# A recommendation tower on one core: dense weight sum, zeros and several steps of three tiles at other places in the engines' orders

## What was changed

The zeros of `embT` are written by ScalarE near its start, where VectorE wrote them after the last match. The sum `w1d` moves from the match step 6 of VectorE to its match step 8. In match 0, TensorE takes both parts of table rows 0 to 3 first, then both parts of the others. Two of the copies into `pairsT` go from VectorE to ScalarE for each of tiles 0 to 2. The order after the matches is new: layer 2 of tile 2 goes behind the Gram step of tile 3, layer 3 of tile 2 goes to the end, with its output in `wide` (`side layer3`) and `h2` doubled; six filler matmuls before layer 1 of tile 3 go; in tile 1 half of layer 1 goes behind the Gram step of tile 2, and VectorE's copies of tile 2 are split around its ReLU.

```diff
@@ -52,7 +52,8 @@
 PAIR = 2
 PAIR_COLS = PAIR * NV
 FIRST_FILLS, FILLS = 8, 26
-ACT_MOVES = [(s, x) for x in (2, 3) for s in range(4)][2:]
+ACT_MOVES = [(s, x) for x in (2, 3) for s in range(4)]
+SPLIT_TILE, BEFORE_RELU = 2, 4
 DVE_MOVES = [(s, x) for x in range(4) for s in range(4) if (s, x) not in ACT_MOVES]
 QUADRANTS = [(s, x) for x in range(4) for s in range(4)]
 LAST_DVE_MOVES = [QUADRANTS[:6], QUADRANTS[:6]]
@@ -133,7 +134,7 @@
         b1_sb = sb("b1_sb", [P, H1 // P])
         b2_sb = sb("b2_sb", [P, H2 // P])
         h1 = sb("h1", [P, H1 // P, P])
-        h2 = sb("h2", [P, H2 // P, P])
+        h2 = [sb(f"h2_{i}", [P, H2 // P, P]) for i in range(2)]
         y = sb("y", [1, B])
 
         bank = ps("bank", [P, 2, 512])
@@ -180,6 +181,8 @@
         h1_moved = [sem("h1_moved0"), sem("h1_moved1")]
         last_h1_full = sem("last_h1_full")
         last_h1_moved = [sem("last_h1_moved0"), sem("last_h1_moved1")]
+        side_full = sem("side_full")
+        side_moved = sem("side_moved")
         out_done = sem("out_done")
 
 
@@ -192,13 +195,14 @@
             early = early[take:]
         assert not early
         steps += [
-            ("gram", 0, 0), ("gram", 0, 1), ("gram", 1, 0), ("gram", 1, 1), ("fields", 2, 0), ("fields", 2, 1),
-            ("layer1", 0, 0), ("fields", 2, 2), ("layer1", 0, 1), ("fields", 2, 3), ("layer2", 0, 0), ("layer2", 0, 1),
-            ("fields", 2, 4), ("layer1", 1, 0), ("layer1", 1, 1), ("layer3", 0, 0), ("gram", 2, 0), ("gram", 2, 1),
-            ("layer2", 1, 0), ("layer2", 1, 1), ("layer1", 2, 0), ("layer1", 2, 1), ("fields", 3, 0), ("fields", 3, 1),
-            ("layer3", 1, 0), ("fields", 3, 2), ("layer2", 2, 0), ("layer2", 2, 1), ("fields", 3, 3), ("fields", 3, 4),
-            ("fields", 3, 5), ("gram", 3, 0), ("gram", 3, 1), ("layer3", 2, 0), ("layer1", 3, 0), ("layer1", 3, 1),
-            ("layer2", 3, 0), ("layer2", 3, 1), ("layer3", 3, 0)]
+            ("gram", 0, 0), ("gram", 0, 1), ("fields", 2, 0), ("gram", 1, 0), ("gram", 1, 1), ("fields", 2, 1),
+            ("layer1", 0, 0), ("layer1", 0, 1), ("fields", 2, 2), ("layer2", 0, 0), ("layer2", 0, 1), ("fields", 2, 3),
+            ("fields", 2, 4),
+            ("layer1", 1, 0), ("layer3", 0, 0), ("gram", 2, 0), ("gram", 2, 1), ("layer1", 1, 1),
+            ("rest of moves", 2, 0), ("layer2", 1, 0), ("layer2", 1, 1), ("layer1", 2, 0), ("layer1", 2, 1),
+            ("layer3", 1, 0), ("fields", 3, 0), ("fields", 3, 1), ("fields", 3, 2), ("fields", 3, 3), ("fields", 3, 4),
+            ("fields", 3, 5), ("gram", 3, 0), ("gram", 3, 1), ("layer2", 2, 0), ("layer2", 2, 1), ("layer1", 3, 0),
+            ("layer1", 3, 1), ("layer2", 3, 0), ("layer2", 3, 1), ("side layer3", 2, 0), ("layer3", 3, 0)]
         BANK = ("fields", "layer2", "layer3")
         bank_steps = [s for s in steps if s[0] in BANK]
 
@@ -250,6 +254,10 @@
         def last_layer1_out(o):
 
             return acc[o // 2][:, 0, :] if o % 2 == 0 else wide[:, o // 2, 0:P]
+
+        def side_out():
+
+            return wide[0:1, 2, 0:P]
 
         def wait_last_layer1(eng, o):
 
@@ -299,6 +307,7 @@
                 sp.dma_start(b1_sb[:, :], b1.rearrange("(k p) -> p k", p=P)).then_inc(w_in, 16)
                 sp.dma_start(b2_sb[:, :], b2.rearrange("(k p) -> p k", p=P)).then_inc(w_in, 16)
 
+            sp.wait_ge(side_moved, 1)
             for i in range(2):
                 sp.wait_ge(bank_moved[i], len(range(i, len(bank_steps), 2)))
             sp.dma_start(out.rearrange("b o -> o b"), y[:, :]).then_inc(out_done, 16)
@@ -361,6 +370,8 @@
             act.wait_ge(ident_ready, 1)
             nc.scalar.activation(pick[:, :, :], ident[0:NM, 0:NM][:, :, None].to_broadcast([NM, NM, P]),
                                  ACT.Copy).then_inc(pick_ready, 1)
+            nc.scalar.activation(embT[:, :, NV:SLOTS], ident[:, 0:SLOTS - NV][:, None, :].to_broadcast([P, B, SLOTS - NV]),
+                                 ACT.Copy, scale=0.0).then_inc(spare_ready, 1)
             act.wait_ge(row_no_ready, 1)
             nc.scalar.activation(minus_row[:, :], row_no[:, :], ACT.Copy, scale=-1.0).then_inc(minus_row_ready, 1)
             act.wait_ge(minus_row_ready, 1)
@@ -417,10 +428,14 @@
                     for o in range(2):
                         last = nc.scalar.activation(h1[:, o, :], acc[0][:, o, :], ACT.Relu, bias=b1_sb[:, o:o + 1])
                     last.then_inc(h1_moved[0], 1)
+                elif kind == "side layer3":
+                    act.wait_ge(side_full, 1)
+                    nc.scalar.activation(by_column(y[:, t * P:(t + 1) * P]), side_out().rearrange(
+                        "o (g v j) -> o g v j", j=NJ, v=PAIR), ACT.Copy).then_inc(side_moved, 1)
                 elif kind == "layer2" and k == 0:
                     n = bank_no(step)
                     wait_bank_full(act, step)
-                    nc.scalar.activation(h2[:, 0, :], bank[:, n % 2, 0:P], ACT.Relu,
+                    nc.scalar.activation(h2[t % 2][:, 0, :], bank[:, n % 2, 0:P], ACT.Relu,
                                          bias=b2_sb[:, 0:1]).then_inc(bank_moved[n % 2], 1)
 
         @block.vector
@@ -465,8 +480,6 @@
                         split(t + 1)
                         masks(t + 1)
                     else:
-                        nc.vector.memset(embT[:, :, NV:SLOTS], 0.0).then_inc(spare_ready, 1)
-                    if t == NM - 3:
                         dve.wait_ge(w1_in, 32)
                         nc.vector.tensor_tensor(w1d[:, :], w1a[:, :], w1b[:, :], ALU.add).then_inc(w1d_ready, 1)
                 elif kind == "fields":
@@ -489,10 +502,16 @@
                         last.then_inc(dve_placed, 1)
                     elif k == 1:
                         dve.wait_ge(fold_done, QUARTERS * (t + 1))
-                        for s, x in DVE_MOVES:
+                        for s, x in DVE_MOVES[:BEFORE_RELU] if t == SPLIT_TILE else DVE_MOVES:
                             dst, src = placed(t, s, x)
                             last = nc.vector.tensor_copy(dst, src)
-                        last.then_inc(dve_placed, 1)
+                        if t != SPLIT_TILE:
+                            last.then_inc(dve_placed, 1)
+                elif kind == "rest of moves":
+                    for s, x in DVE_MOVES[BEFORE_RELU:]:
+                        dst, src = placed(t, s, x)
+                        last = nc.vector.tensor_copy(dst, src)
+                    last.then_inc(dve_placed, 1)
                 elif kind == "layer1" and t == TILES - 1:
                     o = 2 + k
                     wait_last_layer1(dve, o)
@@ -509,7 +528,7 @@
                 elif kind == "layer2" and k == 1:
                     n = bank_no(step)
                     wait_bank_full(dve, step)
-                    nc.vector.tensor_scalar(h2[:, 1, :], bank[:, n % 2, 0:P], b2_sb[:, 1:2], 0.0, ALU.add,
+                    nc.vector.tensor_scalar(h2[t % 2][:, 1, :], bank[:, n % 2, 0:P], b2_sb[:, 1:2], 0.0, ALU.add,
                                             ALU.max).then_inc(bank_moved[n % 2], 1)
                 elif kind == "layer3":
 
@@ -558,7 +577,7 @@
 
                     order = [(r, part) for r in range(ROWS) for part in (hi, lo)]
                     if t == 0:
-                        order.sort(key=lambda x: x[1] is lo)
+                        order.sort(key=lambda x: (x[0] not in MASK_PARTS[0], x[1] is lo))
                     for n, (r, part) in enumerate(order):
                         if part is lo:
                             pe.wait_ge(lo_ready, t + 1)
@@ -604,8 +623,6 @@
                         last.then_inc(wide_full, 1)
                 elif kind == "layer1" and t == TILES - 1:
                     if k == 0:
-                        pe.wait_ge(fold_done, QUARTERS * t + 2)
-                        keep_busy(6)
                         pe.wait_ge(h1_moved[0], t)
                         pe.wait_ge(h1_moved[1], t)
                         pe.wait_ge(act_placed, t + 2)
@@ -653,13 +670,21 @@
                         last = nc.tensor.matmul(bank[:, n, 0:P], w2_sb[:, i, k * P:(k + 1) * P], h1[:, i, :],
                                                 start=(i == 0), stop=(i == H1 // P - 1))
                     last.then_inc(bank_full, 1)
+                elif kind == "side layer3":
+
+                    for i in range(H2 // P):
+                        wait_bank_moved(pe, bank_no(("layer2", t, i)))
+                    for i in range(H2 // P):
+                        last = nc.tensor.matmul(side_out(), w3_sb[:, i:i + 1], h2[t % 2][:, i, :],
+                                                start=(i == 0), stop=(i == H2 // P - 1))
+                    last.then_inc(side_full, 1)
                 elif kind == "layer3":
                     for i in range(H2 // P):
 
                         wait_bank_moved(pe, bank_no(("layer2", t, i)))
                     n = bank_turn(step)
                     for i in range(H2 // P):
```

(2 more changed lines are left out.)

## What the kernel has to compute

```python
def _L0_rec_ref(dense_features, sparse_values):
    B, F, D = (2048, 26, 128)          # here: 512 samples, 26 fields, 128 wide
    sd = jnp.einsum('bfd,bd->bf', sparse_values, dense_features)
    ss = jnp.einsum('bfd,bgd->bfg', sparse_values, sparse_values)
    iu, ju = jnp.triu_indices(F, k=1)
    pairs = ss[:, iu, ju]
    return jnp.concatenate([dense_features, sd, pairs], axis=1)
e = jnp.stack([tbl_0[ids[:, 0]], ..., tbl_25[ids[:, 25]]], axis=1)   # tables of 1000 to 125000 rows
z = _L0_rec_ref(r_dense_features, e)
h = jnp.concatenate([z, r_dense_features], axis=1)
h = jnp.maximum(h @ W_top1 + b_top1, 0.0)    # 607 -> 512
h = jnp.maximum(h @ W_top2 + b_top2, 0.0)    # 512 -> 256
y = h @ W_top3                               # 256 -> 1
```

## The kernel as it stood

| | us |
|---|---|
| median of 3 runs | 110.14 |
| lowest and highest run | 109.68, 110.90 |
| the profiled execution's own time | 110.05 |
| its span | 108.2 |
| TensorE matmul busy | 97.5 (90%) |
| TensorE weight load busy | 82.1 (76%) |
| VectorE busy | 70.7 (65%) |
| ScalarE busy | 56.6 (52%) |
| GpSimd busy | 69.6 (64%) |

### Its profile

The page is one execution under the profiler, slowest core; times in us unless marked ns, Lnnn a source line. Parts: engine busy times, 40 slices in busy tenths (PEclk is TensorE's granted clock), DMA queues, the critical chain, the costliest instruction groups (busy, mean ns, idle before and its releaser), DMA issues.

```text
span 108.2 us, 2477 instructions
## 1 busy us (share of the span) xinstructions
PE 97.5 (90%) x994; PEld 82.1 (76%) x994; DVE 70.7 (65%) x107; ACT 56.6 (52%) x112; POOL 69.6 (64%) x87
## 2 busy tenths in 40 slices
PE   3999969999999999995979997999993988997982
PEld 3698556868686867774869997998984966987981
DVE  0399699999999999999804994212276063177121
ACT  7258282949876784945063869321363223264210
POOL 2777678767777767777777767777767771045000
DMA  2899993659747999342234221122112221000000
GB/s 30 236 254 271 262 232 91 201 138 307 233 114 220 364 322 126 93 100 69 61 86 56 56 55 48 48 71 55 50 48 55 56 62 27 6 0 0 6 0 1
DMA packets 6991, 12.21 MB, mean 113 GB/s; under 512 B 3299, under 2 KB 4107, under 8 KB 6842
## 3 DMA queue, kind: packets, MB, share of 16 engines
q1 hardware_dynamic: 4804, 7.59, 25.7%
q0 software_dynamic: 2176, 4.46, 16.5%
HBM read 11.78 MB, written 0.00 MB: 109 GB/s over the span
## 4 chain that ended last, share of the span: by engine, by line
PE 77%; DVE 10%; ACT 6%; issue 4%; POOL 1%; POOLq 0%
PE acc L570 31%; PE wide L601 9%; PE acc L631 8%; PE bank L580 7%; PE wide L538 5%; PE bank L549 5%; DVE pairsT L494 5%; PE bank L653 4%; DVE folded L482 3%; DVE pairsT L488 2%; PE acc L616 2%; ACT embT L343 2%; PE bank L643 2%; PE wide L616 2%; PE bank L662 2%
## 5 line engine op out<-in xcount | busy, mean ns | idle before, releaser
L320 POOL DMA_INDIRECT rows<-tbl_in,idx x68 | 66.2, 973 | 21.9 <-issue 20.4
L435 DVE TENSOR_TENSOR mask<-wide,row_no 125x2048 fp32r<-125x2048 f32 (+1 forms) x18 | 35.6, 2016 | 2.3 <-PE wide L538 1.5
L570 PE MATMUL acc<-mask,hi 125*128 125x512 f32 x72 | 27.7, 401 | 2.2 <-ACT embT L385 1.3
L570 PE MATMUL acc<-mask,lo 125*128 125x512 f32 x72 | 27.0, 391 | 0.0
L570 PEld LDWEIGHTS acc<-mask,hi 125*128 125x128 f32 x72 | 13.4, 188 | 5.8 <-ACT embT L385 1.5
L601 PE MATMUL wide<-embT 128*64 128x54 f32 x512 | 15.6, 222 | 0.7 <-issue 0.7
L601 PEld LDWEIGHTS wide<-embT 128*64 128x64 f32 x512 | 15.2, 138 | 1.3 <-issue 1.2
L570 PEld LDWEIGHTS acc<-mask,lo 125*128 125x128 f32 x72 | 13.5, 188 | 2.6
L631 PE MATMUL acc<-pairsT,w_sb 128*128 128x128 f32 x96 | 11.4, 276 | 1.7 <-DVE pairsT L494 1.7
L343 ACT ACTIVATE embT<-bank 128x512 f32<-128x512 f32 (+3 forms) x18 | 10.2, 587 | 5.1 <-PE bank L580 5.1
L631 PEld LDWEIGHTS acc<-pairsT,w_sb 128*128 128x128 f32 x96 | 11.0, 192 | 1.9 <-issue 1.9
(11 more groups left out here) (43 smaller groups left out, 85.3 us busy)
## 6 DMA issues: line engine op xcount, KB each, us to landing
raw<-tbl_in SPq DMA_DIRECT2D x9, 448.0 KB
rows<-tbl_in,idx POOLq DMA_INDIRECT x68, 2.6
w_sb<-w1p_in SPq DMA_DIRECT2D x1, 1024.0 KB, 7.1
w_sb<-W_top_in SPq DMA_DIRECT2D x1, 512.0 KB
raw<-tbl_in SPq DMA_DIRECT2D x9, 52.0 KB
denseT<-dense_cols_in SPq DMA_DIRECT2D x1, 256.0 KB
w1a<-W_top_in SPq DMA_DIRECT2D x1, 256.0 KB, 4.2
w1b<-W_top_in SPq DMA_DIRECT2D x1, 256.0 KB, 4.7
```

Of the source, the lines that this page charges most:

```text
L320: pool.indirect_dma_start(out=rows[:, t, n, :], out_offset=None, in_=tables[f], in_offset=bass.IndirectOffsetOnAxis(ap=idx[:, t, f:f + 1], ...
L435: nc.vector.tensor_tensor(mask[:, part[0]:part[-1] + 1, :], wide[0:TP, 2 * (m % 2), :][:, None, :].to_broadcast(shape), row_no[:, part[0]: ...
L570: last = nc.tensor.matmul(dst, part[t % 2][:, r * D:(r + 1) * D], mask[:, r, :], start=(n == 0), stop=(n == len(order) - 1))
```

## On the chip

The kernel now needs 1.4% less time.

| | before | after |
|---|---|---|
| median, 22 runs each (us) | 110.70 | 109.53 |
| lowest run (us) | 109.68 | 108.22 |
| profiled execution, its span (us) | 110.05, 108.2 | 108.22, 106.4 |

The ratio after to before is 0.986, with a 95% interval of 0.9828 to 0.9892: 1.4% faster, about 1.5 us. The ratio leaves out ten of the 22 runs after as slow, three with a mean granted clock of 0.984 (110.70 to 110.96 us) and seven with 1.00 (109.87 to 110.44 us); the medians of all runs differ by 1.17 us.

A forecast was written before the change was run, and what follows sets the result against it. TensorE's order was to run almost without a gap until the last gather, landing at about 91.2 us, took over as the bound; 110.14 - 0.9 + 0.1 gave about 109.3 us, range 108.4 to 110.9.

The forecast's parts named there:

- The term that was mis-sized: Before tile 3's last transpose: the last gather, its cadence untouched, lands at about 91.2 us, so only 0.9 us is gained.
- The step that failed in kind: From the matches to the last fields: Gram steps start some 1.5 us earlier, TensorE some 4 to 5 us earlier at the end.
- the wait of 1.72 us before layer 1 of tile 2: On TensorE: this wait mostly goes, since a half layer and layer 2 of tile 1 stand before it.
- the gathers set a floor: Before the last Gram step: the new transpose can't start before the last gather lands at about 91.2 us; 92.10 before.
- The zeros did fit in ScalarE's idle time: Early on ScalarE: the zeros should fit in its 3.21 us of idle time and cost nothing.
- Layer 3 of tile 2 at the end: At the very end of the kernel: this layer may cost 0.1 us.
- The rival, a lower clock at the last Gram step: TensorE, waiting for gathers, gets 1.2 GHz: 3.94 us takes up to twice as long, about 112.5 us; slower by over 1%: 0.20.

## Review

### Why the prediction held in direction and missed in size

The main cause of the measured 1.4% is the new place of layer 2 of tile 2. Its 2 us stood between the transposes of tile 3 and the last Gram step; now they run while the folds and copies behind that step are under way. With this layer and the six filler matmuls put back, and the rest of the change kept, the kernel took 1.0065 of the time before, against 0.986 for the whole change; the fillers added nothing that shows. With only the new order, and nothing changed in the matches, it took 0.9888.

- The forecast was 109.3 us, 0.8 below a median before of 110.14 us. The median after is 109.53, but the kernel before has a median of 110.70 over this larger set of runs, so the gain is 1.2 us by the medians and 1.5 us by the ratio, up to nearly twice the forecast. That 109.53 lies so near to 109.3 is in part luck.
- The term that was mis-sized: the last gather was said to land at 91.2 us in a cadence that the change doesn't touch, so that only 0.9 us could be won. The last Gram step came 1.9 us earlier in the profile, and the last gather started at 87.63 us and not 88.67. The change does touch the gathers. In each of the three kernels with the sum at match 6 that were profiled, one gather takes 1.55 or 1.56 us instead of 0.94, 0.37 us after the sum's DMAs begin to be issued; in the five with the sum at match 8 none does. That is 0.6 of the 1.04 us. Most of the rest is another long gather near 16 us (1.77 us before, 1.17 after), which varies between the profiles.
- The step that failed in kind: the earlier matches and the sum's move were said to bring about 1.5 us, and TensorE to be 4 to 5 us early at the last fields. TensorE did start the Gram steps 1.17 us early. But the sum's 14 DMAs, issued over 9.75 us, now ran through the Gram steps of tiles 0 and 1, which lost 1.4 us, and the folds came late with them, so that TensorE waited another 1.07 us for the ReLU that ScalarE does behind the folds. So it reached the transposes of tile 3 not early but 0.45 us later than before, although the wait of 1.72 us before layer 1 of tile 2 went as forecast. With only the changes in the matches, two executions at the full clock took 111.76 and 112.37 us against a median of 110.74 before; with only the sum late the kernel took 1.021 of the time. This part of the change costs time by itself. In the whole change its cost hardly shows (0.986 against 0.9888 with the order alone): the head start and about 0.9 us in which TensorE would else wait for the last gather take most of it up.
- That the gathers set a floor held. With the new order alone, the last transpose waits 0.91 us for its gather. In the profile after the change TensorE waits instead for the moves out of the banks (0.37 and 0.55 us) and comes to the last transpose about when its gather lands, 87.63 + 2.5 = 90.1 us. Without the last five gathers the kernel took 0.977, only about 0.9 points less.
- The zeros did fit in ScalarE's idle time: 2.85 us in 3.21. Layer 3 of tile 2 at the end, for which the forecast had 0.1 us, cost nothing that shows: the chain behind the last Gram step is 13.6 us in both.
- The rival, a lower clock at the last Gram step, didn't decide the outcome, but it is real. In three of the 22 executions after the change the mean granted clock was 0.984; they took 110.70 to 110.96 us, more than all others. Where in them it fell is not known. With the sum back at its early place and the rest of the change kept, TensorE waited 2.6 us for gathers in front of that step, was granted 0.50 of its clock from 91 us on, and took 6.03 us for it, 2.1 more than at full clock; three of four executions had a mean granted clock below 1.0. The forecast said up to twice 3.94 us, about 112.5 us in all; with its own 109.3 us that sum is 113.2. The Trainium skill, "TensorE: Matmul & The Clock Gate", section "HAM oscillation — how this bites in real kernels", tells of a kernel that falls to the lower clock in its waits for DMAs; this trace agrees, with waits of 1.07, 0.65 and 0.92 us.

That the move of the sum makes the gaps is shown both ways: made alone it brings them, and with the sum moved back they are gone. That it is the DMAs behind the sum and not the sum itself rests on the times: after the change the sum ends at 50.90 us, the matmuls thin out from 57.0 us, and the gaps stop within 0.7 us of the end of the burst. How the DMAs starve TensorE is not shown. In the gaps it waits for no semaphore that the profile knows, and it gets its matmuls in pulses 0.68 us apart, near the 0.70 us that one of the 14 issues takes on average. The Trainium skill, "Runtime: NRT & Kernel Launch", section "Instruction fetch mechanics", says that each sequencer fetches its instructions in blocks through a DMA queue of its own, mostly hidden. A late block would fit in part: the profile lists single packets of 0.02 MB on an instruction queue, TensorE keeps its full rate for about 3 us of the Gram steps before the gaps begin in four of the five profiles that have them (5 us in the fifth), and the slow matmuls of the matches (about 4 a microsecond, against 33) ran under the same burst without gaps. But such a packet falls between 58 and 61 us in all eight profiles, in the three without gaps too. No run separates a late block from a shared memory port, and fewer or larger DMAs for the sum weren't tried.

### What to carry to other kernels

When an engine's order is rearranged around a step that ends a phase, look for work that doesn't need to be in front of it, and put it where the engine waits for others anyhow; that was worth more here than all the rest of the change, which with this layer back in its place took 0.65% longer than the kernel before. Before an operation is moved, follow what it releases: a 0.68 us sum carried 9.75 us of DMA issues with it, into the stretch where TensorE takes about eight times as many matmuls per microsecond. And slack made in front of a slow stream of gathers is not free: here an emptier TensorE was granted half its clock.

### What the runs showed of the hardware

- A burst of 14 DMAs from SBUF to SBUF, 0.56 to 0.76 us of issue each, took 1.4 to 3.4 us out of a dense stream of small matmuls in five profiles. The same burst beside the large matmuls of the matches took nothing that shows.
- The beginning of that burst made one indirect gather on GpSimd 1.55 us long instead of 0.94, in all three profiles where it began at 46 to 47 us, and in none where it began at 50.9 us or later.
- ScalarE wrote 128x2560 zeros, in runs of five elements, in 2.85 us; VectorE's memset of the same took 2.19.
